# Attention outputs kept by feature: rows moved by DMA and one inverse of the totals per batch, in place of two turns through TensorE

### What does this kernel compute?

```python
h = _layernorm(x) * (1 + ca) + sa
q, k = rope(h @ Wq), rope(h @ Wk)             # 16 heads; 4 key heads, each shared by 4 heads
scores = q @ k^T / sqrt(16) + alibi           # causal
weights = softmax(scores)
out = einsum('bhqk,bhkd->bhqd', weights, v)
x = x + ga * (out.reshape(B, T, 256) @ Wo)
h = _layernorm(x) * (1 + cb) + sb
logits = h @ router_w^T                       # 8 experts, the best 2 are kept
gate = softmax(logits) * top2_mask
x = x + gb * sum_e gate_e * (silu(h @ down_e) @ up_e)
```

### What does the change do?

- `v_all` is set to ones throughout, so the total stands in rows 16 to 31 of each head's 32 rows. `o_t` is no longer turned.
- After each `out_copy`, five DMAs (`spread`) move the half's four rows of totals into `sums` and its four heads' 16 rows each into `o_now_t`, by feature and still undivided.
- Once per batch and half, VectorE inverts the totals (`invert`, 128x64), a DMA lays them out as 16 rows of 512 (`move_inverse`), two TensorE products of 512 columns with a 0/1 matrix spread each head's row over its 16 features (`inverse_by_feature`), and VectorE multiplies (`divide`, 128x1024).
- `turn_out`, `normalise`, `turn_heads` and `copy_heads` go.
- In the loop the last two slots of group n+1 move from the end of group n to the start of group n+1, the maxima's rows of the next group's first half come after slot 13 rather than slot 16, and `weigh` and the slots stand elsewhere among the units.
- The tail has another order on TensorE, VectorE and ScalarE; quad 3's output comes after the first hidden products and the first expert gates.

```diff
@@ SyncE
+            def spread(n, half):
+                b, g = n // KV_HEADS, n % KV_HEADS
+                cols = slice(half * HALF, (half + 1) * HALF)
...
+                sp.wait_ge(o_copied, n * 2 + half + 1)
+                sp.dma_start(sums[32 * g:32 * g + 32, b, half, :],
+                             o_t[HD:P:32, half, :].rearrange("h (a t) -> h a t", t=64)).then_inc(spread_in[half], 16)
+                for head in range(GROUP):
+                    first = g % 2 * 64 + HD * head
+                    sp.dma_start(o_now_t[first:first + HD, b, g // 2, cols], o_t[32 * head:32 * head + HD, half, :]
+                                 ).then_inc(spread_in[half], 16)
+            def move_inverse(b, half):
+                sp.wait_ge(inverted, 2 * b + half + 1)
...
+                sp.dma_start(inverse_rows[:, half * HALF:(half + 1) * HALF].rearrange("h (a t) -> h a t", t=64),
+                             sums[:, b, half, :]).then_inc(inverse_in, 16)
@@ TensorE
-            def turn_out(n, half, bank):
+            def inverse_by_feature(b, half, ps):
+                pe.wait_ge(inverse_in, 16 * (2 * b + half + 1))
+                for c in range(DC):
+                    mm = nc.tensor.matmul(ps[:, c * 512:(c + 1) * 512], spread_sb[0:HEADS, c, :],
+                                          inverse_rows[:, half * HALF:(half + 1) * HALF], start=True, stop=True)
+                mm.then_inc(inverse_mm, 1)
...
             def attend(n):
-                weigh(n - 1, 7)
+                slots_of(n, 18, 19)
                 pair(n, 0)
+                pair(n, 2)
                 slots_of(n + 1, 0, 1)
...
-                ring_event(("turn", n - 1, 1))
...
@@ TensorE, after the last group
-            all_pieces(turn_heads, 2, DC)
-            all_pieces(turn_heads, 3, DC)
+            pe.wait_ge(x_sum, 1)
+            inverse_by_feature(1, 0, inverse_pair[0])
+            turn_sum(0)
+            turn_sum(1)
             all_pieces(output, 2, 4)
+            hidden(0)
+            hidden(1)
+            pe.wait_ge(e_h, DC)
+            inverse_by_feature(1, 1, inverse_pair[1])
             all_pieces(output, 3, 4)
-            for q in (0, 2):
-                for work in (turn_sum, hidden):
-                    work(q)
-                    work(q + 1)
+            turn_sum(2)
+            hidden(2)
+            turn_sum(3)
+            hidden(3)
@@ ScalarE, after the last group
             deviations(0, 2, e_agg, e_std)
-            copy_heads(2)
-            copy_heads(3)
-            deviations(2, 1, e_agg, e_std)
             modulate_sum(0)
-            deviations(3, 1, e_agg, e_std)
             modulate_sum(1)
+            deviations(2, 1, e_agg, e_std)
             hidden_tanh(0)
             hidden_tanh(1)
+            router_exp(0)
+            deviations(3, 1, e_agg, e_std)
             modulate_sum(2)
-            router_exp(0)
             modulate_sum(3)
@@ VectorE
-            def normalise(n, half):
+            def invert(b, half):
+                dve.wait_ge(spread_in[half], SPREAD_IN * KV_HEADS * (b + 1))
+                nc.vector.reciprocal(sums[:, b, half, :], sums[:, b, half, :]).then_inc(inverted, 1)
+            def divide(b, half):
...
+                nc.vector.tensor_tensor(o_now_t[:, b, :, cols], at.rearrange("p (c t) -> p c t", c=DC),
+                                        o_now_t[:, b, :, cols], ALU.mult).then_inc(divided, 1)
...
             normalised(1, e_inv, e_turned, e_x)
+            divide(1, 0)
             add_output(2)
...
             activations(0)
             activations(1)
+            invert(1, 1)
             expert_gates(0)
+            divide(1, 1)
+            add_output(3)
+            inverses(3, 1, e_std, 3, e_inv)
+            normalised(3, e_inv, e_turned, e_x)
             activations(2)
             activations(3)
             expert_gates(1)
```

More of the change, by code:

```diff
@@ L89, in ring_of_group @@
 def ring_of_group(n):
+    ahead = n + 1 < NG
     if n == 0:
-        out = slots(0, *range(LEAD, NSLOTS)) + slots(1, 0, 1) + [("rows", 0, 1)] + slots(1, 2, 3, 4, 5, 6)
-    elif n < NG - 1:
-        out = slots(n + 1, 0, 1, 2) + [("rows", n, 1)] + slots(n + 1, 3, 4, 5, 6)
-    else:
[L96 to L101, removed]
+        out = slots(0, *range(LEAD, NSLOTS)) + slots(1, 0) + [("rows", 0, 1)] + slots(1, *range(1, 14))
+    else:
+        out = slots(n, 18, 19) + (slots(n + 1, 0, 1) if ahead else []) + [("rows", n, 1)]
+        out += slots(n + 1, *range(2, 14)) if ahead else [("inverse", 0, 0), ("inverse", 0, 1)]
+    if ahead:
+        out += [("rows", n + 1, 0)] + slots(n + 1, 14, 15, 16, 17)
     return out
@@ L113, in adaln_block @@
 def adaln_block(nc, x, w_qkv, w_out, w_hidden_router, w_up, cond_t, w_mod, rope_q, rope_k, q_feat, k_feat,
-                masks, ident, rank, out):
+                masks, ident, rank, feature_heads, out):
     ctx = ExitStack()
@@ L192, in adaln_block @@
         k_low = early[:, 5120:6144].rearrange("p (k t) -> p k t", k=2)
-        heads_out = early[:, 0:4096].rearrange("p (t n c) -> p t n c", n=NG, t=TT)
-        o_now_t = early[:, 4096:6144].rearrange("p (c t) -> p c t", c=DC)
+        o_now_t = early[:, 0:4096].rearrange("p (b c t) -> p b c t", b=B, c=DC)
+        inverse_rows = early[0:HEADS, 4096:5120]
+        sums = early[:, 5120:5376].rearrange("p (b a t) -> p b a t", b=B, a=2)
         logits = sb("logits", [P, B * TT, EXPERTS])
@@ L236, in adaln_block @@
         unit_mm, unit_exp = sem("unit_mm"), sem("unit_exp")
-        pv_mm, o_copied, o_turned, o_inv, o_normed = (sem("pv_mm"), sem("o_copied"), sem("o_turned"),
-                                                      sem("o_inv"), sem("o_normed"))
-        heads_mm, heads_t, wo_mm, x_sum = sem("heads_mm"), sem("heads_t"), sem("wo_mm"), sem("x_sum")
+        pv_mm, o_copied, divided = sem("pv_mm"), sem("o_copied"), sem("divided")
+        inverted, inverse_in, inverse_mm = sem("inverted"), sem("inverse_in"), sem("inverse_mm")
+        spread_in = [sem(f"spread_in{half}") for half in range(2)]
+        wo_mm, x_sum = sem("wo_mm"), sem("x_sum")
         e_stat, e_agg, e_std, e_inv, e_x = sem("e_stat"), sem("e_agg"), sem("e_std"), sem("e_inv"), sem("e_x")
@@ L254, in adaln_block @@
         ROWS_IN = 16 * 2
+        SPREAD_IN = 16 * (GROUP + 1)
         def loaded_value(n):
@@ L332, in move_rows @@
                                  max_rows[2 * MAX_PARTS * r:2 * MAX_PARTS * (r + 1), cols]).then_inc(rows_in, 16)
+            def spread(n, half):
+                b, g = n // KV_HEADS, n % KV_HEADS
+                cols = slice(half * HALF, (half + 1) * HALF)
+                if n * 2 + half == 0:
+                    for k in range(2):
+                        sp.wait_ge(parts_dma[k], PARTS_DMA * B)
+                sp.wait_ge(o_copied, n * 2 + half + 1)
[7 more added lines that the diff above has]
+                sp.wait_ge(inverted, 2 * b + half + 1)
+                if b > 0:
+                    sp.wait_ge(inverse_mm, 2)
+                sp.dma_start(inverse_rows[:, half * HALF:(half + 1) * HALF].rearrange("h (a t) -> h a t", t=64),
+                             sums[:, b, half, :]).then_inc(inverse_in, 16)
             store_q(0, high_q, q_high, Q_HIGH)
@@ L371, in _ @@
                     load(n + 2, loaded[(n + 2) % NBUF])
+                if n == NG - 2:
+                    move_inverse(0, 0)
+                    move_inverse(0, 1)
+                if n > 0:
+                    spread(n - 1, 1)
+                spread(n, 0)
                 if n + 1 < NG:
                     move_rows(n + 1, 0)
+            move_inverse(1, 0)
+            spread(NG - 1, 1)
+            move_inverse(1, 1)
             rows = out.rearrange("b (t p) d -> p (b t) d", p=P)
@@ L518, in ring_event @@
                     else:
-                        pe.wait_ge(o_normed, m * 2 + which + 1)
+                        pe.wait_ge(divided, m * 2 + which + 1)
                 kind, m, which = entry
@@ L529, in ring_event @@
                 else:
-                    turn_out(m, which, ps)
+                    inverse_by_feature(m, which, ps)
             def pair(n, u):
@@ L570, in weigh @@
                 if step in FIRST_STEP:
-                    if n == NG - 1 and half == 1:
-                        pe.wait_ge(o_normed, n * 2 + half)
-                    elif n * 2 + half > 0:
+                    if n * 2 + half > 0:
                         pe.wait_ge(o_copied, n * 2 + half)
@@ L587, in weigh, with output @@
                 mm.then_inc(pv_mm, 1)
[L589 to L598, removed]
-                elif q == 3:
[L600 to L616, removed]
+            def output(q, t):
+                b = q // 2
+                pe.wait_ge(divided, 2 if q < 2 else q + 1)
+                pe.wait_ge(gated, b + 1)
+                if q == 2:
+                    pe.wait_ge(unit_exp, NG * UNITS)
+                elif q == 3:
+                    pe.wait_ge(x_sum, 3)
                 pair = output_pair[q]
```

(156 more changed lines are left out.)

91 lines of the change are left out of this document (41 added, 50 removed).

### What did one profiled run look like?

The page is one execution under the profiler, slowest core; times in us unless marked ns, Lnnn a source line. Parts: engine busy times, 40 slices in busy tenths (PEclk is TensorE's granted clock), DMA queues, the critical chain, the costliest instruction groups (busy, mean ns, idle before and its releaser), DMA issues.

```text
span 348.6 us, 7062 instructions
## 1 busy us (share of the span) xinstructions
PE 311.3 (89%) x2800; PEld 173.8 (50%) x2800; DVE 256.1 (73%) x391; ACT 210.8 (60%) x393; POOL 28.4 (8%) x51
## 2 busy tenths in 40 slices
PE   2999689885999999999999999999999799989766
PEld 2648245543345445445435535435444344568754
DVE  4797375999688988887887788788888111269775
ACT  3434304353577867877877877877877884444620
POOL 2011017440000000000000000000000000000110
PEclk9998899998599999999999999999999999999998
DMA  7969697977000700800710530340000000000007
GB/s 234 380 275 274 206 275 255 244 235 174 10 4 22 165 1 6 182 4 2 155 32 4 119 65 4 92 94 4 4 2 4 4 0 2 0 2 0 2 0 242
DMA packets 16786, 32.91 MB, mean 94 GB/s; under 512 B 1905, under 2 KB 7153, under 8 KB 16753
## 3 DMA queue, kind: packets, MB, share of 16 engines
q1 hardware_dynamic: 16480, 31.41, 32.7%
q10 hardware_dynamic: 272, 1.05, 0.7%
HBM read 22.23 MB, written 12.58 MB: 100 GB/s over the span
## 4 chain that ended last, share of the span: by engine, by line
PE 64%; DVE 20%; ACT 6%; DMA 4%; issue 3%; SPq 2%; POOL 0%; POOLq 0%; DVEq 0%; ACTq 0%
PE unit_ps L583 19%; PE unit_ps L550 13%; PE slot_ps L473 12%; DVE neg_max L1255 7%; PE unit_ps L419 4%; ACT probs L942 4%; DVE neg_max L1258 3%; PE slot_ps L620 2%; PE slot_ps L482 2%; PE unit_ps L620 2%; PE unit_ps L561 2%; DVE stats L1160 2%; DMA k_all<-early 1%; DMA k_stack<-k_all 1%; PE unit_ps L430 1%
## 5 line engine op out<-in xcount | busy, mean ns | idle before, releaser
L942 ACT ACTIVATE probs<-unit_ps 128x512 f32<-128x512 f32 x288 | 157.4, 598 | 59.9 <-PE unit_ps L561 32.7
L1255 DVE TENSOR_REDUCE neg_max<-slot_ps 128x2 f32<-128x1024 f32 (+1 forms) x128 | 143.2, 1153 | 26.4 <-PE slot_ps L473 15.0
L473 PE MATMUL slot_ps<-k_stack,q_stack 64*128 64x512 f32 (+3 forms) x384 | 74.0, 420 | 11.6 <-DVE neg_max L1255 5.0
L583 PE MATMUL unit_ps<-probs,v_all 128*32 128x512 f32 (+3 forms) x768 | 79.4, 501 | 0.0
L550 PE MATMUL unit_ps<-q_stack,k_stack 64*128 64x512 f32 (+3 forms) x384 | 70.8, 406 | 6.8 <-ACT probs L942 5.0
L473 PEld LDWEIGHTS slot_ps<-k_stack,q_stack 64*128 64x128 f32 x384 | 34.7, 190 | 51.1 <-issue 21.2
L550 PEld LDWEIGHTS unit_ps<-q_stack,k_stack 64*128 64x128 f32 x384 | 33.6, 188 | 44.4 <-ACT probs L942 40.0
L1258 DVE TENSOR_REDUCE neg_max<-slot_ps 128x4 f32<-128x512 f32 (+1 forms) x32 | 29.8, 953 | 10.1 <-PE slot_ps L482 10.1
L482 PE MATMUL slot_ps<-masks_sb 64*128 64x64 bf16 (+1 forms) x384 | 24.6, 206 | 0.0
L583 PEld LDWEIGHTS unit_ps<-probs,v_all 128*32 128x32 f32 x768 | 16.3, 109 | 14.8 <-ACT probs L942 7.2
L561 PE MATMUL unit_ps<-masks_sb 64*128 64x128 bf16 (+1 forms) x320 | 21.2, 211 | 0.0
(11 more groups left out here) (124 smaller groups left out, 300.6 us busy)
## 6 DMA issues: line engine op xcount, KB each, us to landing
q_stack<-q_all SPq DMA_DIRECT2D x14, 512.0 KB, 6.9
q_all<-early SPq DMA_DIRECT2D x12, 512.0 KB, 3.9
k_stack<-k_all SPq DMA_DIRECT2D x14, 256.0 KB, 7.3
x_sb<-in_x SPq DMA_DIRECT2D x4, 512.0 KB, 7.0
out_y<-x_sb SPq DMA_DIRECT2D x8, 256.0 KB, 2.6
ropeq_sb<-in_rope_q SPq DMA_DIRECT2D x2, 768.0 KB, 9.6
k_all<-early SPq DMA_DIRECT2D x12, 128.0 KB, 4.0
wmod_sb<-in_w_mod ACTq DMA_DIRECT2D x1, 1024.0 KB, 7.8
```

The source lines that it names most:

```text
L473: mm = nc.tensor.matmul(ps[:, at:at + width], q_stack[buf][rows, s, tile * P:(tile + 1) * P], k_stack[buf][rows, lo:hi], start=(i == 0), s ...
L583: mm = nc.tensor.matmul(out_ps[32 * head:32 * head + 32, q_lo:q_lo + width], v_all[:, n, kt, :], probs[:, place(first + j), at:at + width] ...
L942: nc.scalar.activation(probs[:, place(u), :], unit_ps[:, u % 3, :], ACT.Exp).then_inc(unit_exp, 1)
L1255: nc.vector.tensor_reduce(into[:, :, heads[0]], bank[:, :, 0:width], AX.X, ALU.max, negate=True).then_inc(slot_max, 1)
```

### What were the times without the change?

| what | value |
|---|---|
| time, median of 3 | 353.15 us |
| the profiled execution's own time / its span | 350.38 / 348.6 us |
| PE / DVE / ACT busy over the span | 311.3 / 256.1 / 210.8 us |
| chain that ended last, by engine | PE 64%, DVE 20%, ACT 6%, DMA 4%, issue 3% |
| exponentials, ACT L942 x288 | 598 ns each |
| maxima, DVE L1255 x128 | 1153 ns each |
| weighing, PE L583 x768 | 79.4 us busy |
| reciprocal of totals, DVE L1275 x14 | 252 ns each |
| division, DVE L1278 x14 (100 to 290 us) | 424 ns each |
| copies of `o_t`, ACT L959 x16 | first at 84.3, last at 305.7 us |

### What happened to the run time?

The changed kernel took 374.47 us (median of 4 runs, 370.48 to 378.46) against 353.01 us.

What follows compares the result with a forecast made beforehand. The prediction took TensorE to set the attention loop's pace. Minus 9 us up to the last weighing (last group no gain) plus 12 us in the tail gave 356 us from 353.01, range 347 to 363.

Steps and rivals of the forecast that it cites:

- The loop was to give 9 us: Attention loop: removed turns 7.6 us plus perhaps 1 us of TensorE's small waits; last weighing about 9 us earlier.
- fourteen removed turns: Loop ahead of the last group's end: turns of four transposes, one per half group, 0.54 us each, 7.6 us.
- the attention loop runs at TensorE's pace: Middle stretch of the loop: TensorE busy 29.09 of 30 us, VectorE 25.42, ScalarE 22.98.
- The last group was to stay as it was: Last group: removed turns and head turns, about 3.5 us, replaced by products estimated at 3.4 us.
- The four products that replace the turns: Last group: four 512-column products estimated at 0.85 us each, 3.4 us.
- the row named for it: Profile row cited for the last group's products: 1.06 us for four records of 256 columns.
- no gain: Last group: about 3.5 us removed against 3.4 us of new products, so nothing gained.
- The tail was to grow by 12 us: Tail from the last copy of `o_t`: 42.9 us before, about 55 after, 12 us more.
- the series: Tail: last quarter's sums through copy, DMA, inverse, DMA, product, division, then output 3 and later steps, summed serially to about 55 us.
- The forecast's place for the second gates' end: Tail: second expert gates end near 44.5 us after the copy's start.
- the 10.8 us to the end: Tail's last stretch, from 337.81 us in the kernel before, taken as unchanged at 10.8 us.
- The way to a faster kernel that the forecast named: Loop loses TensorE's remaining idle 0.9 us in 30, tail costs 6: 344 us; faster by over 1% had chance 0.24.

### Why was the prediction wrong?

The forecast was 356 us, 347 to 363, slower by over 1% at 0.44; the kernel took 374.47 us. The direction was right, the size was not, and each of the sum's three terms (loop, last group, tail) missed, and a fourth stretch, the opening, wasn't in it.

**The main cause** is the tail's order: quad 3's output (the last 512 tokens) was put behind the hidden products of quads 0 and 1 and the first expert gates. With quad 3's place alone put back, the kernel took 365.83 us where the changed one took 375.86 us and the kernel before 354.8 us: 10.0 of 21.1 us. The forecast had this cause in its sum. The second cause, which it had not, is TensorE's clock behind the products of 16 rows that spread the inverses: with their operands padded with zeros to 128 rows, 371.87 us, 4.0 less. Both together gave 361.19 us, 14.7 less. The 6.4 us that remain lie in the profile's tail (6.6 us longer than before even at a full clock, with VectorE's normalisation and statistics on the chain ahead of the two outputs, and no DMA) and in smaller differences: the last group 1.4 us longer, the opening some microseconds longer, the loop 3.2 us shorter.

**The loop was to give 9 us, it gave 3.3.** The step that failed is pricing the fourteen removed turns at 0.54 us each, since "the attention loop runs at TensorE's pace". The chain of the kernel before holds only six of the turns between 100 and 280 us (0.59 us each), one of the two in each group. And even those were not saved: PE was busy 29.09 of 30 us, but the turns were filler between two pairs of units whose distance the exponentials set. With the turns removed and the loop's order left as it was, the period stayed at 27.5 us, and a turn of 0.66 us became a wait in an unchanged 1.33 us from pair to pair. The 0.5 us a group that were gained came from the new order of units and slots; with it the waits for the maxima were 0.2 us in 110 us, with the old order 2.2 us, turns or not.

**The last group was to stay as it was; it grew by 5.9 us.** The four products that replace the turns were estimated at 3.4 us, 0.85 each; the row named for it, 1.06 us for as many columns, would have given 4.2. At a full clock they took 3.69 us with 16 rows and 3.70 with 128, so that size was about right. The step that failed is "no gain" as the whole account of this stretch: the sum priced what follows at the full clock. In the changed kernel the products took 4.40 us, and with PE recorded as busy 5.00 of 5 us, the granted clock went to 0.81, 0.50 and 0.67 in the three windows of 5 us from 280 us on, that is to the lower of its two levels, 1.2 GHz in place of 2.4, for about 10 of these 15 us, and the pairs and outputs behind took longer (0.79 for 0.50 us, 3.78 for 1.99). Behind these products it fell in all three traces with 16 rows, in one of them for a shorter time (0.78 and 0.88 in two windows, last group 30.94 us), and in none of the four with 128 rows, where the last group took 29.63 or 29.64 us. PE's work ahead was the same in all seven: 3.80 to 3.83 us busy in the 5 us before, at a clock of 1.00. The Trainium skill, "TensorE: Matmul & The Clock Gate", Part 1, says that the gate follows how busy PE has been recently, with 1.2 GHz for idle and 2.4 GHz for busy. Behind PE's waits the traces agree (clock 0.50 from 315 to 320 us in one tail, with PE busy 1.88 us in the 5 us before); behind the 16-row products the recorded busy time was full and the clock fell all the same, and there the measurement decides.

**The tail was to grow by 12 us, it grew by 19.9.** That the late quad 3 costs was right: with it put early the profile's tail is 11.1 us shorter. The step that failed is the size of the series, summed from durations at the full clock. Quad 2's and 3's outputs took 5.20 and 5.72 us in the changed kernel where 3.62 and 3.72 were measured at a clock of 1.00, the product that spreads the last inverse 3.75 for 1.98, quad 2's hidden product 3.56 for 2.12: 6.8 us together, most of the 7.9 us between forecast and tail. The forecast's place for the second gates' end was 44.5 us behind the copy; it was 52.4 (364.99 - 312.63), and the 10.8 us to the end were 10.4.

**What was not in the forecast at all**: the opening, 4.3 us longer to the first copy. Changed kernels with one and the same opening show 86.63 to 89.56 us there, with the low-clock stretches in different places, and a kernel whose loop has the order of before 90.37 us. By the windows the clock was low for about 7 of the first 84 us in the trace before and for 14 to 20 us in the others; of the kernel before there is one trace, from an execution at the low end of its range (350.38 us). So the longer opening goes with the clock and not with the new order; whether the change brings the low clock there stays open.

The way to a faster kernel that the forecast named, a loop without idle time and a tail that costs 6 us, fell with the loop's step: PE's idle time in the loop did not vanish but grew (busy 28.17 of 30 us), as waits for the exponentials.

### What carries over to other kernels?

An instruction's place on the chain doesn't say that its time is saved when it goes: look at the distance between the instructions around it that another engine's round trip sets (here 1.33 us from pair to pair), and count only what the filler exceeds. Where a change shortens a product to few rows or puts a DMA round trip into a tail, price what follows at TensorE's lower clock as well; zero rows up to 128 cost TensorE no time here (1.98 us for a half's products with 16 rows, 1.99 with 128, both at the full clock). In a tail, issue the late half's small transfers ahead of the independent work and consume them behind the first half, so that they don't start only when the other work is done; then look at what VectorE still does ahead of the divisions.

### What did the runs show of the hardware that wasn't expected?

- A stretch in which PE is recorded as fully busy can lose its clock: behind 4.40 us of 16-row products, from 285 to 290 us, a clock of 0.50; the same columns with 128 rows kept it at 1.00 (three traces against four), and the kernel was 4.0 us faster with more rows to read.
- The Trainium skill, "TensorE: Matmul & The Clock Gate", "Why this matters for your kernels", has a product of 32 rows take the same time as one of 128; the traces agree for 16 rows, with 1.98 us for 16 and 1.99 for 128 at a clock of 1.00.
- One tail program with the same waits of PE (2.13, 1.42, 2.43 us) kept the full clock in one trace and lost it in another, a difference of 3.9 us (49.49 and 53.36); the two kernels differ in the loop's order and ran on different chips.
